# Router logits from the centred columns of the first norm, and one more head subtracted by ScalarE in the second group

## The chip, the cores and the metric

The kernel runs on one core of a Trainium2 chip. The metric is the device time of one execution in microseconds (us). The engines are TensorE (PE, its weight loads PEld), VectorE (DVE), ScalarE (ACT), GpSimd (POOL) and SyncE (SP), which issues DMA transfers.

## The reference

One layer of a transformer block on 32 sequences ("items") of 256 tokens and width 128, all in float32. What is computed, cut to what matters:

```
attention: 8 heads in 2 groups of 4, latent keys and values of width 32, causal softmax, then wo
a  = layer_norm(x + attention(x))                      # no gain or bias
n1 = layer_norm(a, g1, be1)
x2 = a + n1 + (n1 @ mix_w + mix_b)
n2 = layer_norm(x2, g2, be2)
p  = softmax(n2 @ router_w)                            # 8 experts
combine = the two largest p of each token
out = layer_norm(a + x2 + sum over the 2 experts of combine * (silu(n2 @ w1 + b1) @ w2 + b2))
```

(The last line follows the kernel's fusion: the residual of the attention block is kept in `x12`, the sum of the first norm's result `x1` and of `x2`.)

## The kernel before

The work has three stages. The attention stage goes over the 32 items. Its loop body `step(b)` holds work on several items at once: scores, softmax and values of item b and b + 1, output projection of b - 2, first norm and mixing of b - 3, router and second norm of b - 4. Items -2 to 11 are written out, items 12 to 27 run in a rolled loop of four items a turn (`in_fours`), and items 28 to 31 are written out again. The last steps of items 28 to 31 then stand in a hand-written order (the `end_` functions), which I call the tail. After it comes the feed-forward stage over 71 blocks of 256 rows gathered by expert, and a last stage that adds and normalises.

Each engine has its own program of these steps and they meet through semaphores; a `wait` holds the engine's queue at that place. So the order of the calls in `step` is the order on the engine.

Within one item TensorE does, in order: `scores` of group 1, `fill` 0 (it transposes the differences), keys and queries of the next item, `fill` 1, values, `fill` 2, then the transposes of x2 (`x2_to_columns`, L856) and of the centred rows (`centred_to_columns`, L836). I call this the first half. The second half is `scores` of group 0 of the next item, its three fills and values, then `values_and_logits` (logits L799, value product L803), `mixed` (L846), `project_out` and `x_to_columns`. `scores` lies in L711 to L721, `fill` in L736.

After the scores of a group VectorE takes the row maxima (L1243, L1244). The subtraction of the maxima is split by heads: `SUB_DVE = (2, 2)` gives VectorE two of the four heads of each group (L1253, L1255), and ScalarE does the others with two instructions a head (L1057). The next scores wait for both (`sub_dve`, `sub_act`), as they overwrite the same four banks. ScalarE also does the exponentials (L1047) and the copies out of the banks (L1067, L1073).

Four more banks are used in turn. `RING` names who takes them in what order, and `ring_free` waits for the last reader of a bank's earlier content.

The centred rows `cen` are transposed to `cenT`, and the product of `cenT` with `m1` (gain times mixing matrix plus identity) gives the mixed rows. VectorE makes x2 from them in `second_norm` (L1300):

```
x2 = mixed * rs1[1] + x1c          # rs1[1]: a scale of each token, x1c = x1 + c1
```

The logits come from x2: TensorE transposes x2, ScalarE copies that to `x2T`, TensorE multiplies by `rgc` (L799), and VectorE's `router` scales by `r2` and adds `rb` (L1278). On GpSimd, `first_roots` computes `rs1` by a power (L538) after `ve1` (L534, L535). It is followed by `x1` (L572) and `x1c` (L575). `cen` is L561 and `enqueue` sends the rows to the experts' queues (L528). `wait_apart` is a wait followed by an increment of a separate semaphore; all waits in GpSimd's attention code are of that kind.

Of the kernel before, what the change touches and what calls it, by code (L numbers as in the profile page):

```python
# [10 lines left out]
ALU = mybir.AluOpType  # L11
# [3 lines left out]
P = 128  # L15
# [4 lines left out]
GROUPS = 2  # L20
REP = HEADS // GROUPS
LAT = 32
# [3 lines left out]
SUB_DVE = (2, 2)  # L26
# [55 lines left out]
def build(nc, x, wq, wk_down, wv_down, wk_up, wv_up, wo, g1, be1, mix_w, mix_b, g2, be2, router_w, w1, b1, w2, b2, out):  # L82
# [21 lines left out]
    with ExitStack() as ctx:  # L104
# [7 lines left out]
        def sem(name):  # L112
# [24 lines left out]
        m1 = sb("m1", [P, P])  # L137
# [3 lines left out]
        rgc = sb("rgc", [P, EXPERTS])  # L141
# [53 lines left out]
        x2T = sb("x2T", [P, T], part=attention)  # L195
# [71 lines left out]
                 "a_dve a_pool b_pool ct_done ct_read m1_done b_dve x2t_done x2t_read lg_done lg_read z2_done "  # L267
# [22 lines left out]
        x2t_done, x2t_read, lg_done, lg_read = (S[n] for n in "x2t_done x2t_read lg_done lg_read".split())  # L290
# [20 lines left out]
        RING = ("f0 k q f1 pv f2 x2t ct", "f0 f1 pv f2 v m1 wvo xt")  # L311
# [5 lines left out]
        def end_bank(name):  # L317

            return {"x2t": R[1], "ranks": R[2], "lg": R[3], "ct": bank[0], "m1": bank[1], "wvo": bank[2],
                    "fold": bank[3]}[name]  # L320
# [10 lines left out]
        def readers(name, half, b):  # L331
# [3 lines left out]
            if name == "pv":  # L335
                return [(yl_read, b.shift(half - 1), 2, 2 - half)]
            sem, d, per, k = {
                "k": (k_read, 1, 1, 1), "q": (q_read, 1, 1, 1), "x2t": (x2t_read, -4, 1, 1),
                "ct": (ct_read, -3, 1, 1),
                "v": (v_read, 1, 1, 1), "m1": (b_dve, -3, B_DVE, 2), "xt": (xt_read, 2, 1, 1),  # L340
                "wvo": (a_dve, -2, A_DVE, 1)}[name]
# [126 lines left out]
        def _(pool):  # L468
# [64 lines left out]
            def first_roots(c):  # L533
# [3 lines left out]
                wait(pool, a_pool, c.n(A_POOL, 3))  # L537
                pool.tensor_tensor(rs1[:].rearrange("p k t -> p (k t)"), ve1[:].rearrange("p k t -> p (k t)"),  # L538
# [51 lines left out]
            def first_root(k):  # L590
                wait(pool, end_dve, at_end("ve1", k))
                pool.tensor_tensor(rs1[:].rearrange("p k t -> p (k t)"), ve1[:].rearrange("p k t -> p (k t)"),
                                   half_neg[:, 0:2 * QT], ALU.pow).then_inc(end_pool, 1)
# [63 lines left out]
        def _(pe):  # L657
# [133 lines left out]
            def values_and_logits(c, old, b):  # L791
                o = ring("v", 1, b)
                if c.exists() or old.exists():
                    ring_free(pe, "v", 1, b)
                if old.exists():
                    wait(pe, x2t_read, old.n(1, 1))
                    for t in range(QT):
                        at = 2 * GROUPS * LAT + t * EXPERTS
                        ins = mm(o[:, at:at + EXPERTS], x2T[:, t * P:(t + 1) * P], rgc[:], start=True, stop=True)  # L799
                    ins.then_inc(lg_done, 1)  # L800
                if c.exists():
# [37 lines left out]
            def mixed(c, b):  # L839
# [9 lines left out]
            def x2_to_columns(c, b):  # L849
                if not c.exists():  # L850
                    return
                o = ring("x2t", 0, b)
                ring_free(pe, "x2t", 0, b)
                wait(pe, b_dve, c.n(B_DVE, 2))
                for t in range(QT):
                    ins = tr(o[:, t * P:(t + 1) * P], x2[:, c.parity, t], ident[:])  # L856
                ins.then_inc(x2t_done, 1)
# [11 lines left out]

            def end_x2(k):  # L870
                o = end_bank("x2t")
                wait(pe, x2t_read, LAST[k].n(1))
                if k == 0:
                    wait(pe, b_dve, LAST[0].n(B_DVE, 2))
                else:
                    wait(pe, end_dve, at_end("x2", k))
                for t in range(QT):
                    ins = tr(o[:, t * P:(t + 1) * P], x2[:, LAST[k].parity, t], ident[:])
                ins.then_inc(x2t_done, 1)

            def end_logits(k):
                o = end_bank("lg")
                wait(pe, lg_read, LAST[k].n(1))
                wait(pe, x2t_read, LAST[k].n(1, 1))
                for t in range(QT):
                    ins = mm(o[:, t * EXPERTS:(t + 1) * EXPERTS], x2T[:, t * P:(t + 1) * P], rgc[:], start=True, stop=True)
                ins.then_inc(lg_done, 1)
# [10 lines left out]
            def end_mixed(k):  # L898
                o = end_bank("m1")
                if k > 1:  # L900
                    wait(pe, end_dve, at_end("x2", k - 1))
                wait(pe, ct_read, LAST[k].n(1, 1))
                for t in range(QT):
                    ins = mm(o[:, t * P:(t + 1) * P], cenT[:, t * P:(t + 1) * P], m1[:], start=True, stop=True)
# [13 lines left out]
            def step(b):  # L918
# [5 lines left out]
                if at == 0:  # L924
                    pe.wait_ge(set_act, 3)
                    pe.wait_ge(set_dve, SET_DVE)
                keys(b.shift(1), b)
# [4 lines left out]
                x2_to_columns(b.shift(-4), b)  # L932
# [7 lines left out]
                values_and_logits(b.shift(1), b.shift(-4), b)  # L940
# [8 lines left out]
            wait(pe, b_dve, LAST[0].n(B_DVE, 2))  # L949
            end_x2(0)  # L950
# [17 lines left out]
            end_x2(2)  # L968
# [727 lines left out]
```

## Time and profile before

| | |
|---|---|
| median of 3 runs | 814.78 us (813.42 to 815.6) |
| profiled execution | 815.32 us |
| its span in the trace | 813.3 us |
| TensorE, VectorE, ScalarE, GpSimd busy in the span | 85%, 76%, 64%, 59% |
| attention loop and what leads to it | up to about 440 us |
| tail | about 440 to 500 us |
| feed-forward stage and last stage | from about 500 us |

Busy shares are averages over stages with different limits; matmuls are pipelined and their ends are modelled, so that a busy TensorE need not be at its peak. The start times in the rows count from the start of the span.

### The profile page before, as it was taken

The numbers are of one execution on the slowest core, as the hardware profiler recorded it, in microseconds if no ns is written. First come the engines' busy times: TensorE is split into PE (matmuls) and PEld (weight loads), VectorE is DVE, ScalarE is ACT, GpSimd is POOL, SyncE is SP. The second block draws the span as 40 slices with busy tenths as digits, with TensorE's granted clock in tenths as the row PEclk, the third lists the DMA queues.
The fourth block names the chain that finished last, engine by engine and source line by source line (L and its number), as shares of the span: only waits on it lengthen the run. The fifth ranks groups of instructions, "written<-read, shape, count | busy, mean of one in ns | idle before, by whom it ended". The sixth has DMA issues, their size and how long they took to land.

```text
span 813.3 us, 28678 instructions
## 1 busy us (share of the span) xinstructions
PE 691.5 (85%) x8227; PEld 613.6 (75%) x8228; DVE 615.6 (76%) x2179; ACT 521.2 (64%) x1289; POOL 483.7 (59%) x700
## 2 busy tenths in 40 slices
PE   6799999999999999999996734999999999998000
PEld 5677888878887878787885733999999999998000
DVE  2546699889989989899987756677777777766685
ACT  2567777777777777777775132666666666664155
POOL 3004357777777777777777663455555555556475
PEclk9899999999999999999999555999999999999555
DMA  3014343522212121222212113222222222221585
GB/s 83 21 30 119 82 117 96 143 60 64 76 55 70 48 77 48 70 58 66 70 49 60 51 35 113 69 73 77 70 79 77 76 75 70 66 78 45 180 267 174
DMA packets 78075, 65.84 MB, mean 81 GB/s; under 512 B 20020, under 2 KB 64543, under 8 KB 78009
## 3 DMA queue, kind: packets, MB, share of 16 engines
q1 hardware_dynamic: 69368, 47.95, 21.9%
q0 software_dynamic: 8640, 17.06, 6.4%
q8 instruction: 34, 0.56, 0.3%
q14 instruction: 33, 0.26, 0.1%
HBM read 41.04 MB, written 24.84 MB: 81 GB/s over the span
## 4 chain that ended last, share of the span: by engine, by line
PE 49%; issue 15%; DVE 14%; POOL 13%; DMA 3%; ACT 2%; SPq 1%; DVEq 1%; POOLq 1%; ACTq 0%
PE bank L1015 16%; PE scores L1003 4%; PE scores L1004 4%; PE bank L736 4%; PE scores L1005 4%; POOL queue_scratch L528 4%; PE bank L751 2%; DVE negm L1244 2%; POOL r L647 2%; PE bank L991 2%; PE scores L711 2%; PE bank L755 2%; PE bank L777 2%; PE bank L787 2%; ACT diff L1057 1%
## 5 line engine op out<-in xcount | busy, mean ns | idle before, releaser
L631 POOL DMA_INDIRECT y_scratch<-yb,dest x142 | 137.9, 971 | 119.9 <-DVE gate_b L1624 94.8
L1171 ACT ACTIVATE hT<-scores,b_cur 128x256 f32<-128x256 f32 x284 | 111.3, 474 | 75.1 <-PE scores L1005 74.1
L1047 ACT ACTIVATE probsT<-bank 128x512 f32<-128x512 f32 x192 | 113.3, 609 | 44.5 <-PE bank L736 44.5
L1015 PE MATMUL bank<-w_sb,hT 128*128 x1136 | 138.3, 275 | 0.0
L1015 PEld LDWEIGHTS bank<-w_sb,hT 128*128 128x128 f32 x1136 | 132.3, 192 | 0.0
L736 PE MATMUL bank<-ident,diff 128*128 128x128 f32 x768 | 117.4, 283 | 2.1 <-ACT ys L1073 1.3
L1243 DVE TENSOR_REDUCE negm<-scores 128x4 f32<-128x1024 f32 x64 | 78.3, 1223 | 31.6 <-PE scores L721 30.1
L736 PEld LDWEIGHTS bank<-ident,diff 128*128 128x128 f32 x768 | 84.1, 142 | 21.4 <-issue 13.4
L1057 ACT ACTIVATE diff<-scores,negm 128x256 f32<-128x256 f32 (+1 forms) x256 | 86.9, 433 | 6.6 <-DVE negm L1244 6.5
L1003 PE MATMUL scores<-zT_hi,w_cur 128*128 128x256 f32 x284 | 86.7, 305 | 0.0
L528 POOL DMA_INDIRECT queue_scratch<-rows_all,slots x64 | 65.3, 1020 | 26.5 <-issue 20.4
L1004 PE MATMUL scores<-zT_lo,w_cur 128*128 128x256 f32 x284 | 80.8, 284 | 0.0
L1005 PE MATMUL scores<-zT_hi,w_cur 128*128 128x256 f32 x284 | 80.4, 283 | 0.0
L528 POOL DMA_INDIRECT queue_scratch<-stage,slots x64 | 64.8, 1012 | 24.7 <-issue 15.7
L1630 DVE CAST w_cur<-w_sb 128x512 fp32r x71 | 32.4, 457 | 51.0 <-issue 31.6
L751 PE MATMUL bank<-probsT,v_sb 128*32 128x256 f32 (+1 forms) x1024 | 66.6, 332 | 0.6 <-DVE logits L1278 0.4
L561 POOL TENSOR_TENSOR cen<-a_sb,mv 128x256 f32<-128x256 f32 x29 | 18.2, 628 | 81.8 <-DVE mv L1289 81.2
L755 PE MATMUL bank<-probsT,ones_col 128*32 128x256 f32 (+1 forms) x1024 | 65.0, 326 | 0.0
L1073 ACT COPY ys<-bank 128x512 f32<-128x512 f32 x64 | 38.6, 603 | 28.5 <-PE bank L755 28.5
L711 PE MATMUL scores<-k_sb,q_sb 32*128 32x256 f32 x512 | 45.7, 424 | 12.8 <-ACT diff L1057 10.6
L1004 PEld LDWEIGHTS scores<-zT_lo,w_cur 128*128 128x128 f32 x284 | 55.0, 194 | 0.0
L1003 PEld LDWEIGHTS scores<-zT_hi,w_cur 128*128 128x128 f32 x284 | 54.7, 193 | 0.4 <-ACT w_cur L1180 0.4
(226 smaller groups left out, 1699.0 us busy)
## 6 DMA issues: line engine op xcount, KB each, us to landing
xb<-queue_scratch SPq DMA_DIRECT2D x71, 132.0 KB, 2.1
rec_bc<-recips_scratch SPq DMA_DIRECT2D x128, 64.0 KB
yv<-y_scratch SPq DMA_DIRECT2D x32, 256.0 KB, 3.1
xq<-in_L_attn_x SPq DMA_DIRECT2D x32, 128.0 KB, 2.4
xr<-in_L_attn_x SPq DMA_DIRECT2D x32, 128.0 KB, 2.4
w_sb<-in_L_ffn_w SPq DMA_DIRECT2D x16, 256.0 KB
out<-o_sb SPq DMA_DIRECT2D x16, 256.0 KB, 2.5
y_scratch<-yb,dest POOLq DMA_INDIRECT x142
```

The lines of the kernel that those rows point to most:

```text
L528: pool.indirect_dma_start(out=queue_d, out_offset=bass.IndirectOffsetOnAxis(ap=slots[:, q.parity, k, t:t + 1], axis=0), in_=row, in_offset ...
L631: pool.indirect_dma_start(out=y_d, out_offset=bass.IndirectOffsetOnAxis(ap=dest[:, p, m:m + 1], axis=0), in_=yb[:, p, m, :], in_offset=Non ...
L736: ins = tr(o[:, r * P:(r + 1) * P], diff[:, g, r, at:at + P], ident[:])
L751: mm(o[LAT * r:LAT * (r + 1), at:T], v_sb[:, p, n, g, :], pt, start=first, stop=not first, skip_group_check=True)
L755: ins = mm(o[LAT * r:LAT * (r + 1), T + at:2 * T], ones_col[:], pt, start=False, stop=not first, skip_group_check=True)
L1003: mm(o, hi, zT_hi[:, p], start=True, stop=False)
L1004: mm(o, hi, zT_lo[:, p], start=False, stop=False)
L1005: ins = mm(o, lo, zT_hi[:, p], start=False, stop=True)
L1015: ins = mm(bank[4 + p][:, m * P:(m + 1) * P], hT[:, p, f, m * P:(m + 1) * P], w2_sb[:, bass.ds(e, 1), f, :].rearrange("p e d -> p (e d)"), ...
L1047: nc.scalar.activation(probsT[:, g, f].rearrange("p r k -> p (r k)"), ring(f"f{f}", g, c)[:], ACT.Exp).then_inc(exp_done, 1)
L1057: ins = nc.scalar.activation(diff[:, g, r, at:at + n], X[:, r, at:at + n], ACT.Identity, bias=negm[:, g, t, r:r + 1])
L1171: nc.scalar.activation(hT[:, p, f, :], bank[2 * p + f // 2][:, (f % 2) * BLOCK:(f % 2 + 1) * BLOCK], ACT.Silu, bias=b1_cur[:, p, f:f + 1]) ...
```

## The change

The logits are linear in x2, and x2 is linear in the mixed rows and the centred rows. So they can be computed from the centred columns `cenT` directly. The mixing matrix is widened from 128 to 144 columns: `m1`, `rgc`, and `m1r` = `m1` times `rgc`. The product then holds, beside the mixed rows, two groups of 8 numbers for each token. VectorE combines them:

```
pre0 = (cen @ m1r) * rs1[1] + c1r          # half_logits
pre  = (cen @ rgc) * rs1[0] + pre0         # all_logits
logits = pre * r2 + rb                     # finish_logits
```

The transposes of x2, the copy to `x2T` and the logits' own product go, with their semaphores and their ring place (it stays empty as `free`). `m1r` and `c1r` are computed once, in the first items, by two transposes, a copy and two products. ScalarE subtracts three of the four heads in group 1 and VectorE one. GpSimd waits for the last item's `pre` before it overwrites `rs1`, since `all_logits` reads it.

```diff
-SUB_DVE = (2, 2)
+SUB_DVE = (2, 1)
...
+        WIDE = P + 2 * EXPERTS
+        m1x = sb("m1x", [P, WIDE])
+        m1, rgc, m1r = m1x[:, 0:P], m1x[:, P:P + EXPERTS], m1x[:, P + EXPERTS:]
...
-        RING = ("f0 k q f1 pv f2 x2t ct", "f0 f1 pv f2 v m1 wvo xt")
+        RING = ("f0 k q f1 pv f2 free ct", "f0 f1 pv f2 v m1 wvo xt")
...
-                "v": (v_read, 1, 1, 1), "m1": (b_dve, -3, B_DVE, 2), "xt": (xt_read, 2, 1, 1),
+                "v": (v_read, 1, 1, 1), "m1": (pre_dve, -3, 2 * QT, 2 * QT), "xt": (xt_read, 2, 1, 1),
...
-            if name == "v":
-                found.append((lg_read, b.shift(-4), 1, 1))
...
                 wait(pool, a_pool, c.n(A_POOL, 3))
+                if c.shift(-1).exists():
+                    wait(pool, pre_dve, c.n(2 * QT))
                 pool.tensor_tensor(rs1[:].rearrange("p k t -> p (k t)"), ve1[:].rearrange("p k t -> p (k t)"),
...
-            def values_and_logits(c, old, b):
+            def value_columns(c, b):
                 o = ring("v", 1, b)
-                if c.exists() or old.exists():
+                if c.exists():
                     ring_free(pe, "v", 1, b)
-                if old.exists():
-                    wait(pe, x2t_read, old.n(1, 1))
-                    for t in range(QT):
-                        at = 2 * GROUPS * LAT + t * EXPERTS
-                        ins = mm(o[:, at:at + EXPERTS], x2T[:, t * P:(t + 1) * P], rgc[:], start=True, stop=True)
-                    ins.then_inc(lg_done, 1)
...
-                    ins = mm(o[:, t * P:(t + 1) * P], cenT[:, t * P:(t + 1) * P], m1[:], start=True, stop=True)
+                    ins = mm(o[:, t * WIDE:(t + 1) * WIDE], cenT[:, t * P:(t + 1) * P], m1x[:], start=True, stop=True)
...
-                x2_to_columns(b.shift(-4), b)
                 centred_to_columns(b.shift(-3), b)
...
-                values_and_logits(b.shift(1), b.shift(-4), b)
+                value_columns(b.shift(1), b)
+                if at == 0:
+                    o = ring("m1", 1, b)
+                    ring_free(pe, "m1", 1, b)
+                    tr(o[:, 0:P], m1, ident[:])
+                    tr(o[:, P:2 * P], c1[:], ident[:]).then_inc(set_pe, 1)
+                if at == 1:
+                    o = ring("m1", 1, b)
+                    ring_free(pe, "m1", 1, b)
+                    mm(o[:, 0:EXPERTS], cenT[:, 0:P], rgc, start=True, stop=True)
+                    mm(o[:, EXPERTS:2 * EXPERTS], cenT[:, P:2 * P], rgc, start=True, stop=True).then_inc(set_pe, 1)
...
-            end_x2(0)
...
-            end_logits(0)
             end_mixed(1)
             count_ranks(LAST_PAIRS[0], end_bank("ranks"))
-            end_x2(1)
-            end_logits(1)
             fold_b1(0)
...
-                d = b.shift(-4)
-                move(d, x2t_read, b, "x2t", 0, x2T[:], x2t_done, lg_done, d.n(1))
                 d = b.shift(-3)
                 move(d, ct_read, b, "ct", 0, cenT[:], ct_done, m1_done, d.n(1))
...
+            def finish_logits(c):
+                for t in range(QT):
+                    ins = v.scalar_tensor_tensor(logits[:, c.parity, t], pre[:, c.parity, t], r2[:, t:t + 1], rb[:],
+                                                 ALU.mult, ALU.add)
+                ins.then_inc(lg_read, 1)
+
+            def half_logits(c, o):
+                for t in range(QT):
+                    at = t * WIDE + P + EXPERTS
+                    v.scalar_tensor_tensor(pre0[:, t], o[:, at:at + EXPERTS], rs1[:, 1, t:t + 1], c1r[:],
+                                           ALU.mult, ALU.add).then_inc(pre_dve, 1)
+
+            def all_logits(c, o):
+                wait(dve, pre_dve, c.n(2 * QT, QT))
+                wait(dve, lg_read, c.n(1, -1))
+                for t in range(QT):
+                    at = t * WIDE + P
+                    v.scalar_tensor_tensor(pre[:, c.parity, t], o[:, at:at + EXPERTS], rs1[:, 0, t:t + 1], pre0[:, t],
+                                           ALU.mult, ALU.add).then_inc(pre_dve, 1)
...
-                    wait(dve, x2t_done, c.n(1, -1))
                     wait(dve, z2_done, c.n(1, -1))
+                    wait(dve, pre_dve, c.n(2 * QT))
                     o = ring("m1", 1, b)
+                    half_logits(c, o)
                     for t in range(QT):
-                        v.scalar_tensor_tensor(x2[:, c.parity, t], o[:, t * P:(t + 1) * P], rs1[:, 1, t:t + 1], x1c[:, t],
-                                               ALU.mult, ALU.add).then_inc(b_dve, 1)
+                        v.scalar_tensor_tensor(x2[:, c.parity, t], o[:, t * WIDE:t * WIDE + P], rs1[:, 1, t:t + 1],
+                                               x1c[:, t], ALU.mult, ALU.add).then_inc(b_dve, 1)
+                    all_logits(c, o)
```

The tail is changed alike: `end_x2` and `end_logits` go on TensorE, `end_x2` on ScalarE, and VectorE's `end_norm` has `half_logits` and `all_logits` around x2.

## Rows read from the trace of the kernel before

**Rows 1.** The page, parts 1 and 2: busy us by engine, granted clock in 40 slices

```profile
PE 691.5 (85%) x8227; PEld 613.6 (75%) x8228; DVE 615.6 (76%) x2179; ACT 521.2 (64%) x1289; POOL 483.7 (59%) x700
...
PEclk9899999999999999999999555999999999999555
```

**Rows 2.** Busy time by stretch: unrolled items, rolled loop (us, busy by engine, clock, DMA)

```profile
95.00:160.00 65.00, 64.73 (x946) 53.76 (x948) 57.28 (x177) 50.04 (x124) 41.39 (x68) 1.00 0.42 110
201.00:411.00 210.00, 205.78 (x3000) 169.62 (x2996) 189.90 (x586) 159.49 (x393) 158.41 (x249) 1.00 0.23 62
```

**Rows 3.** Order of time, TensorE, one unrolled item: start us, us, line, names, count

```profile
113.20 0.71 PE L711 MATMUL scores<-k_sb,q_sb 32*128 32x256 f32 x8
...
114.68 1.03 PE L777 MATMUL bank<-xT,wk_rep 128*128 128x256 f32 x4
115.54 1.03 PE L787 MATMUL bank<-xT,absq 128*128 128x256 f32 x4
...
118.87 0.38 PE L856 MATMUL bank<-ident,x 128*128 128x128 f32 x2
119.09 0.38 PE L836 MATMUL bank<-ident,cen 128*128 128x128 f32 x2
119.40 0.71 PE L711 MATMUL scores<-k_sb,q_sb 32*128 32x256 f32 x8
...
123.34 0.51 PE L799 MATMUL bank<-rgc,x2T 128*128 128x8 f32 x4
123.70 0.64 PE L803 MATMUL bank<-wkv_sb,xT 128*128 128x64 f32 x4
...
126.04 0.50 PE L711 MATMUL scores<-k_sb,q_sb 32*128 32x256 f32 x4
```

**Rows 4.** Order of time, ScalarE, the same item

```profile
117.09 0.60 ACT L1047 ACTIVATE probsT<-bank 128x512 f32<-128x512 f32 x1
117.58 1.36 ACT L1057 ACTIVATE diff<-scores,negm 128x256 f32<-128x256 f32 x4
118.79 0.62 ACT L1073 COPY ys<-bank 128x512 f32<-128x512 f32 x1
```

**Rows 5.** Order of time, ScalarE and TensorE, an early item

```profile
60.89 1.38 ACT L1057 ACTIVATE diff<-scores,negm 128x256 f32<-128x256 f32 x4
...
62.41 0.71 PE L711 MATMUL scores<-k_sb,q_sb 32*128 32x256 f32 x8 [0.62 <-ACT diff L1057]
...
68.39 0.71 PE L711 MATMUL scores<-k_sb,q_sb 32*128 32x256 f32 x8
```

**Rows 6.** Waits of TensorE in the rolled loop: us in total, times, longest

```profile
PE scores L711 <- ACT diff L1057: 3.5, 8, 0.6
```

**Rows 7.** Groups by line, GpSimd, rolled loop: busy us, mean ns, idle before

```profile
L538 POOL TENSOR_TENSOR rs<-ve,half_neg 128x4 f32<-128x4 f32 x16 | 16.7, 1043 | 2.9 <-POOL ve L535 2.9
...
L572 POOL TENSOR_TENSOR x<-cen,rs 128x256 f32<-128x256 f32 x16 | 11.0, 688 | 5.2 <-POOL rs L538 5.2
...
L561 POOL TENSOR_TENSOR cen<-a_sb,mv 128x256 f32<-128x256 f32 x16 | 10.1, 632 | 0.2
```

**Rows 8.** Groups by line and form, VectorE, rolled loop

```profile
L1253 DVE TENSOR_TENSOR diff<-scores,negm 128x512 f32<-128x512 f32 x32 | 22.1, 692 | 3.7
...
L1255 DVE TENSOR_TENSOR diff<-scores,negm 128x256 f32<-128x256 f32 x32 | 13.3, 415 | 0.0
...
L1278 DVE SCALAR_TENSOR_TENSOR logits<-bank,r,rb 128x8 f32<-128x8 f32 x32 | 5.6, 218 | 0.0
```

**Rows 9.** One line, VectorE, rolled loop: duration ns as minimum, median, maximum

```profile
L1367 DVE TENSOR_TENSOR picked<-first_hot,place x8: 195/514/612, 225.1 to 409.5; 128x32 f32<-128x32 f32 x8
```

**Rows 10.** Order of time in the tail, TensorE and VectorE

```profile
454.37 2.06 PE L914 MATMUL scores<-wvo,ylT 128*128 128x128 f32 x8
...
456.46 0.42 DVE L1473 TENSOR_TENSOR a_sb<-scores,xr 128x256 f32<-128x256 f32 x1 [0.54 <-PE scores L914]
```

More of the change, by code:

```diff
@@ L194, in build @@
         x2 = sb("x2", [P, 2, QT, D], part=attention)
-        x2T = sb("x2T", [P, T], part=attention)
+        pre0 = sb("pre0", [P, QT, EXPERTS], part=attention)
+        pre = sb("pre", [P, 2, QT, EXPERTS], part=attention)
         st2 = sb("st2", [P, QT, 6], part=attention)
@@ L868, in fold_b1 @@
                     ins.then_inc(fold_pe, 1)
[L870 to L887, printed above, removed]
             def end_centred(k):
@@ L947, in _ @@
             in_fours(pe, NB, step, **LAG)
-            wait(pe, b_dve, LAST[0].n(B_DVE, 2))
-            end_x2(0)
+            wait(pe, pre_dve, LAST[0].n(2 * QT, 2 * QT))
             values(LAST[3], 1, LAST[3].shift(1))
@@ L1098, in step @@
                 subtract(b.shift(1), 0)
+                if isinstance(b.group, int) and b.off == 0:
+                    wait(act, set_pe, 7)
+                    cp(cenT[:], ring("m1", 1, b)[:, 0:2 * P]).then_inc(set_act, 1)
                 d = b.shift(2)
@@ L1117, in end_choice @@
                 nc.scalar.activation(expd[:], shifted[:], ACT.Exp).then_inc(r_act, 1)
-            def end_x2(k):
-                d = LAST[k]
-                wait(act, x2t_done, d.n(1, 1))
-                wait(act, lg_done, d.n(1))
-                cp(x2T[:], end_bank("x2t")[:, 0:T]).then_inc(x2t_read, 1)
             def end_centred(k):
@@ L1271, in router @@
                 if c.exists():
-                    if b.shift(1).exists():
-                        wait(dve, v_read, b.shift(1).n(1, 1))
-                    wait(dve, lg_done, c.n(1, 1))
+                    wait(dve, pre_dve, c.n(2 * QT, 2 * QT))
                     wait(dve, b_pool, c.n(B_POOL, 3))
-                    for t in range(QT):
-                        at = 2 * GROUPS * LAT + t * EXPERTS
-                        ins = v.scalar_tensor_tensor(logits[:, c.parity, t], ring("v", 1, b)[:, at:at + EXPERTS],
-                                                     r2[:, t:t + 1], rb[:], ALU.mult, ALU.add)
-                    ins.then_inc(lg_read, 1)
+                    finish_logits(c)
+            def finish_logits(c):
[15 more added lines that the diff above has]
+                                           ALU.mult, ALU.add).then_inc(pre_dve, 1)
             def stats(src, st, mv, done, value):
@@ L1418, in step @@
                     setup_rest()
+                if isinstance(b.group, int) and b.off == 1:
+                    dve.wait_ge(set_pe, 8)
+                    o = ring("m1", 1, b)
+                    link(v.tensor_copy(m1r, o[:, 0:EXPERTS]))
+                    link(v.tensor_copy(c1r[:], o[:, EXPERTS:2 * EXPERTS]))
             in_fours(dve, NB, step, **LAG)
@@ L1462, in end_logits @@
                 c = LAST[k]
-                wait(dve, lg_done, c.n(1, 1))
                 wait(dve, end_pool, ROOTS.index(f"r2 {k}") + 1)
-                o = end_bank("lg")
-                for t in range(QT):
-                    ins = v.scalar_tensor_tensor(logits[:, c.parity, t], o[:, t * EXPERTS:(t + 1) * EXPERTS],
-                                                 r2[:, t:t + 1], rb[:], ALU.mult, ALU.add)
-                ins.then_inc(lg_read, 1)
+                finish_logits(c)
             def end_first(k):
```

51 lines of the change are left out of this document (20 added, 31 removed).

## The prediction, on record before the run

> **What bounds the kernel now.** I read the busy shares and the clock row of the page first, then the busy time by stretch, then the order of time on TensorE and ScalarE inside one item, then the groups of GpSimd and VectorE in the rolled loop, and last the tail behind the attention loop. TensorE is busy 85% of the span at a granted clock of 0.8 of full speed or more until the tail, where it is 0.5 [rows 1]. By stretch it is 64.73 of 65 us in the unrolled items before the loop, and 205.78 of 210 us in the loop itself, where VectorE has 189.90 and GpSimd 158.41 [rows 2]. The reader is to see that no engine is plainly alone: the share of TensorE falls from 99.6% to 98.0%, and VectorE's rises from 88% to 90%.
>
> One item of the unrolled part takes 126.04 - 113.20 = 12.84 us, in two halves: 6.20 us from the scores of group 1 (113.20) to the scores of the next item's group 0 (119.40), then 6.64 us to the next scores of group 1 (126.04). None of the rows between carries a wait, so TensorE sets that pace [rows 3]. In the loop an item takes 210 / 16 = 13.1 us, because 16 of the L538 fall in 210 us [rows 7], so something adds 0.3 us per item there. TensorE then waits at the scores in every second item, 8 times for 3.5 us, put down to ScalarE's subtraction [rows 6]. GpSimd on the other hand does not wait at all: L561, which needs VectorE's first statistics, stood idle 0.2 us in all 16 items. Its idle time is latency between its own steps (L538 after its own L535, L572 after its own L538) [rows 7]. I read this as GpSimd's chain being full in the loop. VectorE has no real wait either, but it holds time that can give: L1367 takes from 0.195 to 0.612 us for the same 32 elements [rows 9], so it is stretched by what GpSimd does beside it. That makes VectorE follow GpSimd's phase. The feed-forward stage after the loop is not touched.
>
> **The change, on TensorE.** Removed per item: the two transposes of x2 (L856), 119.09 - 118.87 = 0.22 us, and the four passes for the logits (L799), 123.70 - 123.34 = 0.36 us. Added: the mixing product has 144 columns instead of 128. Four passes of 256 columns are paced 115.54 - 114.68 = 0.86 us, so 16 columns more in four passes are 0.86 x 16/256 = 0.05 us [rows 3]. The wait on the ring before the value product loses its second condition. Alone this is 0.53 us less per item: 0.22 in the first half (6.20 to 5.98), 0.31 in the second (6.64 to 6.33).
>
> **The change, on ScalarE.** Removed: the copy to x2T, which lies after the subtraction of group 1. Added: one more head in that subtraction. The two heads now start at 117.58 and the next copy at 118.79, so a head costs 1.21 / 2 = 0.605 us, and the last piece ends at 117.58 + 1.36 = 118.94 [rows 4]. With three heads it ends at 119.55. The subtraction cannot start sooner: the exponential before it (L1047) started at 117.09, right when TensorE had filled its bank, and TensorE's part ahead of that is not changed. The scores of the next item's group 0 wait for this subtraction. How long after it shows where they do wait: a subtraction ended at 60.89 + 1.38 = 62.27 and the scores began at 62.41, 0.14 us later [rows 5]. That puts the scores at 119.55 + 0.14 = 119.69, which is 6.49 us after 113.20. TensorE wanted them at 5.98, so it stalls 0.51 us, and the half is 0.29 us longer than before. Queued behind the longer subtraction on ScalarE are the copy of ys and the exponential of f2; TensorE needs those only after the next scores, and the removed copy gives 0.25 us back. What is late next is therefore only the scores. Item: 6.49 + 6.33 = 12.82 us against 12.84. **The saving is spent, not kept.** Over the 8 items from the fourth to the loop that is 0 us; bounds: +0.05 a item to -0.1 a item, +0.4 to -0.8 us.
>
> **The first items.** The first four items have no x2 to transpose and no logits yet, so they lose without winning. There the scores start at 68.39, 5.98 us after 62.41 [rows 5]; with three heads it is 6.49, so +0.51. The items before it lack the two transposes of L836 as well, 0.22 us if paced like those of L856, so the same end of the subtraction costs them 0.51 to 0.73, and I take 0.6: 0.5 + 3 x 0.6 = +2.3 us. To this come the two transposes and four small passes of the new setup, once, about 0.22 + 0.36 = 0.6 us by the same rows as above, in a part where TensorE is full. Sum +2.9 us; bounds +1 (if the slack of TensorE before the group 1 scores takes some) and +4.
>
> **The loop.** There GpSimd sets the pace, and the change gives it one more wait per item, in front of the L538. One wait in front of an operation shows as 2.9 / 16 = 0.18 us (L538), two as 5.2 / 16 = 0.33 us (L572) [rows 7]. So +0.15 us an item; the lower bound is 0, if the wait is passed while something else runs, and I take 0.13. For 16 items of the loop and 4 after it that is +2.6 us, with bounds 0 and +3. TensorE with ScalarE would need 12.82 there, below 13.1 + 0.13, so it does not decide, but it does not help either.
>
> VectorE gets, per item: one head fewer to subtract in group 1. A 512 element piece takes 0.692 us and a 256 element one 0.415, so 1.08 ns an element: (256 + 128) elements less are -0.41 us. It gets four small operations on 8 elements more. One takes 0.218 us from issue to end [rows 8]; issued back to back they overlap, as two heads on ScalarE do, and I take 0.13 each, +0.53 us, the bounds being 0.10 and 0.218 (+0.40 to +0.87). The logits now read SBUF instead of a bank: 0. Net +0.12 us, bounds -0.01 to +0.46. The wait of the second pair on the first is passed while the two x2 operations run. Cover for this: the stretched time of L1367 and its like, up to 0.612 - 0.195 = 0.42 us each, shrinks when VectorE comes later. If that cover is gone, 20 items cost 20 x 0.12 = 2.4 us in place of, not on top of, the 2.6 us.
>
> A rule bears on the small operations. The Trainium skill, page "VectorE: DVE Perf Modes", section "The TRN2 errata", says that each VectorE instruction pays a fixed part however small it is, and gives 120 cycles plus one per element for a source in PSUM at 0.96 GHz. An estimate by that page is 128 / 0.96 = 133 ns each, 0.53 us for four, where the full duration of the row would give 0.87 us. A second rule, page "GPSIMD Engine Reference", section "Specifications", says that GpSimd shares its SBUF interfaces with VectorE and that VectorE's instructions with two SBUF inputs collide; the spread of L1367 in [rows 9] agrees.
>
> **The tail.** TensorE no longer has the transpose and logits steps between the last mixing products. The fold and the projection of item 30 stand in its queue behind the logits of item 29, and the projection starts at 454.37. VectorE's a_sb waited 0.54 us for it [rows 10], which is what can be won there. Against it VectorE pays the four small operations in each of three items, 0.53 us each, partly in waits of this kind. I take -0.3 us, bounds -1.5 and +1.5.
>
> **Sum.** 0 + 2.9 + 2.6 - 0.3 = +5.2 us. The profiled execution took 815.32 us for a span of 813.3; the median of the runs is 814.78, 0.54 below it. 815.32 + 5.2 - 0.54 = 820.0 us. What a measurement of this kernel can tell from no change is about 0.3%, 2.4 us.
>
> **Rivals.**
> *The saving is kept (faster).* If the third head on ScalarE is ready in time, because the subtraction starts before the point I gave or a head costs less, TensorE keeps 0.53 us in some 28 items: 815 - 14.8 = 800 us. It decides if the subtraction of three heads ends by 118.87, when the last transpose now begins. Against: 0.6 us is missing in [rows 4]. For: VectorE frees its part earlier, and the logits leave the way of the value product. A half of it gives 808. Chance 0.13, for 798 to 811.
>
> *Nothing seen.* The loop's pace is not that of GpSimd's waits, the extra wait is hidden, and the loss of the first items is partly given back in the tail: +1 us, 816. For: GpSimd's busy time is only 75% of the loop. Chance 0.24, for 812.4 to 817.2.
>
> *VectorE becomes the bound.* The four small operations cost 0.87 us and its waits on its own results are exposed, so that it gains 0.46 us an item beyond its cover in 24 items: +11 us, with the first items +14: 829 us. It decides when the net goes over the stretched time of about 0.4 us an item. Against: the x2 operations lie between the dependent pairs. Chance 0.13, for 824 to 832.
>
> *My forecast*, 820, own range 817 to 824. Chance 0.50. The third head decides early, GpSimd's wait in the loop.
>
> The range 809 to 825 leaves out most of the first rival and most of the third. Slower by over 0.3%: 0.50 + 0.13 = 0.63; within: 0.24; faster: 0.13.
>
> **What would show it.** In the profile after: in the unrolled items the two halves at about 6.5 and 6.3 us, with a wait of TensorE at the scores of group 0 on ScalarE's subtraction of about 0.5 us; before, that wait is absent. Halves of 5.98 and 6.33 would prove me wrong and the first rival right. In the first items the first half longer by 0.5 to 0.6 us. In the loop 13.2 us or a bit more an item, GpSimd's L538 with 0.33 us idle before it in place of 0.18, and GpSimd still never waiting for VectorE; if instead GpSimd waits for VectorE's statistics, VectorE has become the bound. On VectorE, four more operations of 0.22 us, the group 1 subtraction at 0.42 and 0.28 us, and a shorter stretch of L1367. The clock row should be that of before; another dip in the first tenth would add time for which I have no row.

## The result, and the profile after

The changed kernel takes 834.89 us, the median of 4 runs (830.89 to 838.59), against 814.1 us (812.48 to 815.6, 4 runs) beside it: ratio 1.0259, 95% interval 1.0213 to 1.0305. The forecast was 820.0 us with a range of 809 to 825. The sign was right, and the time lies 15 us above the forecast and 10 us outside the range. The profiled execution took 834.26 us for a span of 832.2.

First the page of the changed kernel, parts 1 and 2, which answers to [rows 1].

```profile
PE 683.8 (82%) x8041; PEld 600.3 (72%) x8042; DVE 618.1 (74%) x2309; ACT 529.9 (64%) x1322; POOL 484.2 (58%) x700
...
PEclk9999999999999989989999655899999999999555
```

No engine is busier as a share of the span, and four of the five rows are lower, so the time went into waiting. The clock row has two new dips ahead of the tail, an 8 where [rows 1] has a 9. Busy time by stretch answers to [rows 2].

```profile
95.00:160.00 65.00, 61.91 (x908) 50.30 (x912) 57.50 (x196) 51.31 (x131) 40.21 (x69) 1.00 0.43 115
201.00:411.00 210.00, 190.14 (x2683) 152.94 (x2676) 175.82 (x598) 150.95 (x378) 148.83 (x231) 0.96 0.21 59
```

In the unrolled items TensorE is idle 3.1 us of 65 in place of 0.3, about 0.55 us more an item, near the 0.51 foreseen. In the loop it is idle 20 us of 210, and VectorE, which now has more to do, is busy 14 us less than before. So the loop holds something that stops both. One unrolled item on TensorE answers to [rows 3]:

```profile
121.19 0.71 PE L716 MATMUL scores<-k_sb,q_sb 32*128 32x256 f32 x8 [0.45 <-ACT diff L1031]
...
127.48 0.71 PE L716 MATMUL scores<-k_sb,q_sb 32*128 32x256 f32 x8
...
133.98 0.71 PE L716 MATMUL scores<-k_sb,q_sb 32*128 32x256 f32 x8 [0.45 <-ACT diff L1031]
```

The halves are 127.48 - 121.19 = 6.29 us and 133.98 - 127.48 = 6.50 us, and the wait of 0.45 us that was not there before stands where it was forecast. ScalarE's side of it, against [rows 4], is the subtraction of three heads (two instructions each, so x6), 1.98 us in place of 1.36:

```profile
119.06 1.98 ACT L1031 ACTIVATE diff<-scores,negm 128x256 f32<-128x256 f32 x6
```

Now the waits in the loop, all engines, us in total, times and longest. [Rows 6] had 3.5 us for the scores, in 8 waits of at most 0.6.

```profile
PE scores L716 <- ACT diff L1031: 17.0, 18, 3.3
...
POOL cen L565 <- DVE mv L1268: 10.8, 3, 4.0
DVE negm L1208 <- issue: 10.1, 3, 3.4
ACT diff L1031 <- DVE negm L1209: 9.5, 7, 2.7
```

Each line is followed to the next: TensorE waits for ScalarE's subtraction, ScalarE for VectorE's maxima, GpSimd for VectorE's statistics. VectorE itself stands idle three times, up to 3.4 us, and waits for nothing that the profile shows (`issue`). The order of time on VectorE around one of them:

```profile
234.60 0.19 DVE L1322 TENSOR_REDUCE top_max<-logits 128x4 f32<-128x32 f32 x1
234.82 0.19 DVE L1323 TENSOR_TENSOR shifted<-logits,top_max 128x32 f32<-128x32 f32 x1
238.42 1.23 DVE L1208 TENSOR_REDUCE negm<-scores 128x4 f32<-128x1024 f32 x1 [3.41 <-issue]
```

Its branch at the end of the loop's body is recorded at 234.9, inside that gap. The loop runs four times, so it is taken three times, and there are three such gaps: 3.41, 3.44 and 3.21 us. The kernel before has 0.44 us at the same place. The DMA queues of both kernels from 240 to 380 us name what is moved there. First the kernel before, then the one after (packets, MB, share of 16 engines):

```profile
q1 hardware_dynamic: 10799, 5.72, 16.5%
q0 software_dynamic: 1423, 3.04, 6.2%
```

```profile
q1 hardware_dynamic: 9624, 4.97, 13.5%
q0 software_dynamic: 1216, 2.57, 5.4%
q14 instruction: 11, 0.09, 0.2%
```

The changed kernel fetches instructions all through the loop, 8 KB at a time, and two of these transfers (236.4 and 238.8 us) lie right behind the branch. TensorE waits 3.2 us for the scores behind the first gap, and after the three gaps its granted clock is 0.5 for 3.4, 6.8 and 6.8 us. The pairs of items that hold a gap take 30.2, 31.1 and 31.1 us; the pairs without one take 26.8.

In span the account is: item 4 starts 1.3 us later than before (76.0 against 74.7), items 4 to 11 take 1.0 us less, items 12 to 27 take 226.5 us in place of 209.8, which is +16.8, the next two +0.1, and what comes behind the start of item 30 takes +1.7 us. (An item starts here with its scores of group 1.) The sum is the 18.9 us between the spans.

### The profile page after: what moved, and what is told of

Its sections match the earlier page's. It is cut to its first block, busy times and chain, and to the rows that moved or that the text cites. A ratio compares the mean times of both kernels' runs of the same rounds, so it can differ in the third digit from the quotient of the medians.

```text
span 832.2 us, 28410 instructions
## 1 busy us (share of the span) xinstructions
PE 683.8 (82%) x8041; PEld 600.3 (72%) x8042; DVE 618.1 (74%) x2309; ACT 529.9 (64%) x1322; POOL 484.2 (58%) x700
## 4 chain that ended last, share of the span: by engine, by line
PE 43%; issue 16%; DVE 16%; POOL 13%; ACT 7%; DMA 3%; POOLq 1%; DVEq 1%; SPq 1%; ACTq 0%
PE bank L989 15%; ACT diff L1031 4%; PE scores L978 4%; PE scores L977 4%; PE scores L979 4%; POOL queue_scratch L530 3%; PE bank L741 3%; PE scores L716 2%; PE bank L965 2%; DVE negm L1209 2%; PE bank L756 1%; PE bank L792 1%; PE bank L782 1%; PE bank L760 1%; POOL rs L542 1%
## 5 line engine op out<-in xcount | busy, mean ns | idle before, releaser
L741 PE MATMUL bank<-ident,diff 128*128 128x128 f32 x768 | 120.6, 289 | 1.9 <-ACT ys L1047 1.9
L1031 ACT ACTIVATE diff<-scores,negm 128x256 f32<-128x256 f32 x320 | 107.3, 443 | 12.2 <-DVE negm L1209 12.2
L741 PEld LDWEIGHTS bank<-ident,diff 128*128 128x128 f32 x768 | 86.6, 144 | 21.1 <-issue 12.5
L530 POOL DMA_INDIRECT queue_scratch<-rows_all,slots x64 | 65.1, 1017 | 26.7 <-issue 18.5
L530 POOL DMA_INDIRECT queue_scratch<-stage,slots x64 | 65.6, 1025 | 24.7 <-issue 16.6
L716 PE MATMUL scores<-k_sb,q_sb 32*128 32x256 f32 x512 | 47.7, 439 | 34.3 <-ACT diff L1031 31.0
L1613 DVE CAST w_cur<-w_sb 128x512 fp32r x71 | 32.2, 453 | 50.7 <-issue 30.2
L756 PE MATMUL bank<-probsT,v_sb 128*32 128x256 f32 (+1 forms) x1024 | 68.6, 341 | 0.6 <-DVE pre L1258 0.3
L760 PE MATMUL bank<-probsT,ones_col 128*32 128x256 f32 (+1 forms) x1024 | 66.7, 333 | 0.0
L716 PEld LDWEIGHTS scores<-k_sb,q_sb 32*128 32x128 f32 x512 | 22.6, 189 | 48.0 <-issue 48.0
```

The source lines that it names most:

```text
L530: pool.indirect_dma_start(out=queue_d, out_offset=bass.IndirectOffsetOnAxis(ap=slots[:, q.parity, k, t:t + 1], axis=0), in_=row, in_offset ...
L716: mm(X[:, r, 0:T], q_sb[lat, p, g, P:T], k_sb[lat, p, g, :], start=True, stop=False, skip_group_check=True)
L741: ins = tr(o[:, r * P:(r + 1) * P], diff[:, g, r, at:at + P], ident[:])
L1031: ins = nc.scalar.activation(diff[:, g, r, at:at + n], X[:, r, at:at + n], ACT.Identity, bias=negm[:, g, t, r:r + 1])
```

## The experiments

### Where the loop lies in VectorE's program

VectorE's loop has 321 instructions before, from number 484 of its program to 804, and 342 after, from 529 to 870. (In the traces the first branch back is record 803 and 869 of VectorE, one lower, and it is one lower in the moved kernels too.) The first two kernels move each loop by waits that are met long before, in VectorE's setup; every two such lines compile to one instruction.

```diff
+            for _ in range(180):
+                dve.wait_ge(const_ready, 2)
```

> The kernel after with 90 waits that are already met added to VectorE's program far ahead of the rolled loop, in a stretch where it stands idle 6.8 us; the work is the same, only the place of the loop in VectorE's instruction stream moves, from instruction 529 to 619. Theory A (where the loop's body of 342 instructions lies in the stream decides whether VectorE fetches it anew at each turn): the three gaps of 3.4 us at the turns of the loop go, the items of 17.3 and 18.2 us become 13.4, so some 12 us less, about 822 us. Theory B (the body is simply too long at 342 instructions against 321 before): the gaps stay, 835 us. Theory C (the gap is a wait for another engine's data): the gaps stay.

> The kernel before with 62 waits that are already met, at the same place: its loop of 321 instructions starts at instruction 546 of VectorE's program and not 484. Theory A: gaps of 3.4 us appear at the turns of the loop in a kernel that has none of the change, some 12 us more, about 826 us. Theory B and C: no gaps, 814 to 815 us.

The changed kernel moved to 619 has no gap and takes 825.13 us; the kernel before moved to 546 has gaps of 3.14 to 3.35 us and takes 827.5. The first lost about 2 us at its start to the 90 waits themselves (first scores at 19.73 us against 17.79). So two more kernels laid the waits into two idle stretches.

> The changed kernel with its loop at the same place in VectorE's program as in the first shifted run, but with the 90 waits that only move it laid into two stretches in which VectorE is idle. Theory, the waits themselves cost that run about 2 us at its start and the gap at the turn depends on the place of the loop alone: no gap over 1 us at the turns, the pair of items at 26.7 us, the time 823 us. Rival, the waits of the first shifted run cost nothing: 825 us again. If the place isn't what counts, the gaps of 3.2 to 3.4 us return and the time is above 830 us.

> The kernel before with 130 waits more on VectorE ahead of the loop, so that its loop of 321 instructions begins at 614 of VectorE's program: at 484 it had no gap at the turn, at 546 it had gaps of 3.1 to 3.4 us. Theory, the loop's place against fixed borders of the program, 256 apart, decides: no gap over 1 us at the turns, and 814 to 817 us. Rival, any longer or later program brings the gaps: three gaps of over 3 us and 826 us or more.

Neither has a gap: 822.33 us for the changed kernel, 816.99 us for the one before. I took the borders to be 256 instructions apart, until a run made for another question (four small operations, below) had gaps of 4.1 to 4.2 us at 625 to 961, where by that reading there should be none. The transfers of that run fall where VectorE's program reaches 449, 705 and 961, and in others at 193, 321 and 577. Borders 128 apart, at 65 and so on, fit all of them: a loop that touches three stretches stays, one that touches a fourth is fetched again at every turn. Two kernels one wait apart and a third asked whether that is so.

> The changed kernel with 52 waits ahead of the loop, laid into idle stretches of VectorE, so that the loop of 342 goes from 581 to 922: inside the three stretches of 128 that begin at 577, 705 and 833. Theory: no gap, 822 us, as with 90 waits. Rival, the stretches of 128 are a misreading: gaps of 3 us and 830 us or more.

> The kernel before with 28 waits ahead of the loop: the loop of 321 goes from 512 to 832, the last instruction ahead of the border at 833. Theory: no gap, 814 to 817 us. Rival (a border anywhere else): gaps of 3 us at each turn, 825 us or more.

> The kernel before with 29 waits ahead of the loop, one more than the run beside it: the loop goes from 513 to 833, so its branch alone lies behind the border. Theory: three gaps of over 3 us and 825 us or more from that one instruction. Rival: a tie with the run beside it.

In the table each ratio is against the kernel before in the same round, whose median there was 812.7 to 814.1 us.

| kernel | VectorE's loop | borders inside | gap at the turn, us | median us | ratio to before |
|---|---|---|---|---|---|
| before | 484 to 804 | 577 705 | 0.4 | 814.1 | 1 |
| before, +28 | 512 to 832 | 577 705 | 0.4 | 817.14 | 1.0055 [1.0026, 1.0085] |
| before, +29 | 513 to 833 | 577 705 833 | 4.5 to 4.9 | 831.33 | 1.0234 [1.0194, 1.0273] |
| before, +62 | 546 to 866 | 577 705 833 | 3.1 to 3.4 | 827.5 | 1.0167 [1.0116, 1.0218] |
| before, +130 | 614 to 934 | 705 833 | 0.5 | 816.99 | 1.0029 [1.0007, 1.0051] |
| after | 529 to 870 | 577 705 833 | 3.2 to 3.4 | 834.89 | 1.0259 [1.0213, 1.0305] |
| after, +52 | 581 to 922 | 705 833 | 0.5 | 821.61 | 1.0119 [1.0077, 1.0161] |
| after, +90 | 619 to 960 | 705 833 | 0.4 | 822.33 | 1.0088 [1.0062, 1.0115] |
| before with small operations | 600 to 936 | 705 833 | 0.4 to 0.5 | 823.14 | 1.0127 [1.0096, 1.0158] |
| before with small operations | 625 to 961 | 705 833 961 | 4.1 to 4.2 | 833.1 | 1.0227 [1.019, 1.0265] |

One wait that is met at once, long before the loop, makes 831.33 - 817.14 = 14.2 us, because it pushes the loop's branch behind 833. That size is rough: there are 2 runs with 29 waits, and the 8 with 28 fall into two groups, 813.5 to 815.1 and 819.2 to 820.0. The order of time on VectorE at the first turn, with 28 waits and then with 29:

```profile
231.11 0.19 DVE L1346 TENSOR_TENSOR shifted<-logits,top_max 128x32 f32<-128x32 f32 x1
231.70 1.22 DVE L1247 TENSOR_REDUCE negm<-scores 128x4 f32<-128x1024 f32 x1 [0.40 <-issue]
```

```profile
230.82 0.19 DVE L1346 TENSOR_TENSOR shifted<-logits,top_max 128x32 f32<-128x32 f32 x1
235.65 1.22 DVE L1247 TENSOR_REDUCE negm<-scores 128x4 f32<-128x1024 f32 x1 [4.64 <-issue]
```

The place of the loop is shown as the cause, and the transfers that come and go with the gaps say that it is a fetch. Its size is 13.3 us between the changed kernel and the same kernel moved by 52, and 14.2 us between the two kernels one wait apart. In the profiled executions items 12 to 27 take 226.5 us against 213.5 in the first pair and 225.4 against 209.8 in the second. The kernel before moved by 62 has the gaps too, but its items 12 to 27 take only 218.6 us against 209.7: there one gap of three was followed by half clock. The gaps are longest where the branch alone lies behind a border (at 833 and at 961, 4.1 to 4.9 us) and shorter where 34 and 38 instructions do (3.1 to 3.4 us); why is open. What also stays open is why moving the kernel before without a gap costs anything: +28 and +130 are 4.4 and 3.6 us above the kernel before of their round in the medians, while the span of the profiled execution is 812.6 us with 28 waits against 813.3 without.

### The third head, and each part of the change alone

`SUB_DVE` says how many of four heads VectorE subtracts in each half. The first kernel undoes that part of the change (moved by 90, so without a gap), the second does it alone.

```diff
-SUB_DVE = (2, 1)
+SUB_DVE = (2, 2)
```

> As the first kernel, and with two heads on VectorE in both groups again, so ScalarE subtracts two and two. If ScalarE's third head is what held TensorE: the first half of an unrolled item falls from 6.50 us to 5.98 or a little over, the second stays at 6.3, about 0.45 us an item in the items up to the loop, 5 us for eleven of them; in the loop less than that, as GpSimd or VectorE needs 13.1 us or more there. About 816 us, or 5 to 7 us below the first kernel. If the loop too is held by ScalarE, 10 us or more below it. If VectorE is the bound in the loop, the added 0.4 us an item on it eats the gain there and the whole is 2 to 5 us below the first kernel.

> The kernel before with three heads of group 1 subtracted by ScalarE, nothing else. By the order of time the subtraction of group 1 then ends 0.6 us later and the first half of an unrolled item takes 6.5 us in place of 6.2 (5.9 in the first items), so +0.3 us an item and +0.6 in the first four: 4 to 5 us more up to the loop. In the loop TensorE has 0.3 us to spare an item, so little more: 818 to 821 us. A theory that VectorE is the bound in the loop gives a gain of 0.4 us there in each of 20 items, -8 us, against that loss: 811 us.

The changed kernel with two heads runs its items 3 to 5 in 5.98 + 6.30 us: TensorE's saving is there when ScalarE is not late. It does not last, even ahead of the loop: item 6 takes 6.81 + 7.83 us, and items 4 to 11 take 104.9 us against 104.0 with three heads. The kernel takes 824.29 us (1.0135, 1.0093 to 1.0176), not the 5 to 7 us below 825.13 that were expected, because in the loop a pair of items now takes 27.0 us. The kernel before with three heads on ScalarE has 6.50 + 6.64 us from item 4 on and takes 818.51 us (1.0049, 1.0028 to 1.0071). Its pair in the loop is 26.3 us against 26.2: twice 6.50 + 6.64, so there TensorE with ScalarE sets the pace, and VectorE's lighter load buys nothing. So the third head costs TensorE what was forecast, and in the changed kernel it gives VectorE room, 27.0 us a pair without it and 26.7 with it.

### What sets the pace of the loop

The forecast said GpSimd, because it never waits for VectorE there. Six kernels try this. The first gives GpSimd of the kernel before one more wait, ahead of the L538 of [rows 7]; the second moves its x12 sum into the idle time ahead of that line; the third takes the changed kernel (moved by 90) and doubles rs1, so that the new wait goes.

```diff
-        rs1 = sb("rs1", [P, 2, QT], part=attention)
+        rs1 = sb("rs1", [P, 2, 2, QT], part=attention)
...
-                if c.shift(-1).exists():
-                    wait(pool, pre_dve, c.n(2 * QT))
```

> The kernel before with one more wait of GpSimd ahead of the power that makes rs1, on a value that has long been reached. If GpSimd's own chain sets the pace of the rolled loop: the idle time before that power goes from 0.18 to 0.33 us, and each item of the loop grows by it, 26.2 to about 26.5 us for two items, 2 to 3 us in all, about 817 us. If VectorE or TensorE sets it: no change, 814 us.

> The kernel before with GpSimd's sum x12 moved in its queue between the two ve1 operations and the power, so that the power's wait is passed while the sum runs; no operation is added or taken away. If GpSimd's chain sets the pace of the loop: 0.15 to 0.18 us less an item there, 26.2 to 25.9 us for two items, down to the 25.7 us that TensorE needs: 2 to 3 us less, about 811.5 us. If another engine sets it: 814 us.

> The shifted kernel after (three heads on ScalarE in group 1) with rs1 in two buffers by parity, so that GpSimd needs no wait for the last item's logits. If GpSimd sets the pace of the loop: 26.7 us for two items becomes 26.4, about 3 us less than the 825 of the shifted kernel. If VectorE does: no change.

One more wait costs 1.004 (1.001 to 1.007), 815.71 us, and 0.13 us a pair, where GpSimd loses 0.2: its idle time ahead of the power is 4.5 us in 16 times in place of 2.9. The moved sum brings nothing (813.88 us, 1.0, 0.9978 to 1.0022). And with GpSimd's wait gone from the changed kernel the loop stays as it was, 26.8 us a pair against 26.7, and 823.96 us (1.0122, 1.0086 to 1.0158). GpSimd's groups in the loop, first of the changed kernel moved by 90, then with rs1 doubled:

```profile
L542 POOL TENSOR_TENSOR rs<-ve,half_neg 128x4 f32<-128x4 f32 x16 | 16.7, 1043 | 5.2 <-POOL ve L537 5.2
```

```profile
L540 POOL TENSOR_TENSOR rs<-ve,half_neg 128x4 f32<-128x4 f32 x16 | 16.7, 1043 | 2.9 <-POOL ve L537 2.9
...
L563 POOL TENSOR_TENSOR cen<-a_sb,mv 128x256 f32<-128x256 f32 x16 | 10.1, 629 | 0.6
```

The wait did what was forecast to GpSimd, 5.2 / 16 = 0.33 us in place of 0.18, and its removal gave that back; the pace of the loop stayed the same. The fourth kernel is the changed one with two heads on VectorE and the moved sum, the fifth and sixth load VectorE of the kernel before with four small operations an item that feed nothing:

> The shifted kernel with two and two heads, and with the sum x12 between the ve1 operations and the power, so that both waits ahead of the power are passed while the sum runs. If GpSimd sets the pace of the loop: 27.0 us for two items becomes 26.4, about 6 us less than the 824 of the kernel with two and two heads alone, 818 us. If VectorE does, which has 0.4 us an item more to do here than with three heads on ScalarE: no change, 824 us.

```diff
+                    for k in range(2):
+                        for t in range(QT):
+                            v.scalar_tensor_tensor(spare[:, k, t], o[:, t * EXPERTS:(t + 1) * EXPERTS],
+                                                   rs1[:, k, t:t + 1], rb[:], ALU.mult, ALU.add)
```

> The kernel before, with two heads on ScalarE in both halves and its own order, plus four VectorE operations of 8 elements an item that feed nothing, and with its rolled loop placed where the earlier runs showed no idle gap of VectorE at the turn. The added work is 4 x 0.13 to 0.22 us = 0.53 to 0.88 us of VectorE an item. Theory, VectorE sets the pace of the rolled loop: the pair of items goes from 26.2 us to 27.0 or more, 12 pairs' worth of items in the loop take about 5 to 10 us, the time is 820 to 826 us, while the unrolled items 3 to 5 stay at 12.84 us. Rival, GpSimd or TensorE sets it: the pair stays within 0.2 us of 26.2 and the time is 814 to 817 us.

> The kernel before with the four idle 8 element operations of VectorE an item, now with its loop of 337 at instruction 600 of VectorE's program instead of 625. The transfers of instructions in the traces come every 128 instructions of VectorE, at numbers 65, 193, 321 and so on; a loop that touches three such stretches had no gap so far, one that touches four had one, and the run before this touched a fourth with its last instruction alone (961). Theory: at 600 it touches three, no gap over 1 us, and the pair of items in the loop takes 27.0 to 27.1 us, as it did away from the gaps, against 26.2: time 819 to 822 us. If VectorE did not set the pace, the pair would be 26.2 and the time 814 to 816. If the loop's length of 337 is what brings the gaps, they stay and the time is 832 us or more.

Two heads and the moved sum: 820.62 us (1.0088, 1.0054 to 1.0122), pair 26.8. That is between the 818 expected if GpSimd set the pace and the 824 expected if VectorE did. Against two heads alone (824.29 us, pair 27.0) the moved sum brings 3.7 us in the medians, whose intervals overlap, and 1.4 us over the loop in the traces; so GpSimd's order is not indifferent when VectorE has this much to do. The small operations at 625 fell into the fetch (833.1 us, 1.0227, 1.019 to 1.0265), which spoils it for this question and made the borders plain. At 600 there is no gap, the unrolled items 4 and 5 stay at 6.20 + 6.64, and the loop's pair is 26.9 us against 26.2: 823.14 us (1.0127, 1.0096 to 1.0158). That is 1 us above the 819 to 822 expected. The loop accounts for 5.4 us; items 4 to 11 take 105.9 us against 104.5, so the added load slows some unrolled items too. VectorE's load sets most of the loop's pace, then. That fits its own record over three turns: the durations of its instructions in a pair of items sum to 26.8 us before, in a period of 26.3 (they overlap a little), 27.6 in 26.7 in the changed kernel moved by 90, and 28.2 in 26.9 with the small operations. Its instructions follow each other almost without a wait. Busy time in the loop, for the changed kernel moved by 52 and for the small operations at 600, in the columns of [rows 2]:

```profile
201.00:411.00 210.00, 196.38 (x2874) 158.70 (x2870) 190.03 (x643) 160.84 (x402) 156.85 (x246) 1.00 0.23 62
```

```profile
201.00:411.00 210.00, 202.13 (x2936) 165.76 (x2925) 190.80 (x634) 155.30 (x386) 158.24 (x242) 1.00 0.22 61
```

VectorE is at 190 us of 210 in both, as in [rows 2], though it was given more work an item. I read that as its full load here, where 90% looks as if 10% were left. TensorE falls from 205.78 to 196.38 and 202.13, so it is not the bound in either. No experiment took work off VectorE in the changed kernel beyond the third head, so the last word on what holds the pair at 26.7 us is argued and not shown.

## Why the prediction was wrong, point by point

**No term for the fetch: the step that failed.** The sum had TensorE, ScalarE, GpSimd, VectorE and the tail, and put the turns of the loop at nothing without giving a reason. The change makes VectorE's program 45 instructions longer ahead of the loop and 21 in it, and with that the loop touches a fourth stretch of 128. It costs 13 to 14 us, which is nearly all of the 15 us missed. The Trainium skill, page "Runtime: NRT & Kernel Launch", section "Instruction fetch mechanics", says that a taken branch whose target is outside the engine's present window of two pages must first fetch it; the gaps of 3.1 to 4.9 us agree. That section counts in pages of 256 instructions; here the transfers of VectorE are of 8 KB, one every 128 instructions, and the loop at 625 to 961 has gaps that borders 256 apart do not explain, so the measurement decides.

**The unrolled items: right.** 6.49 + 6.33 us forecast, 6.50 + 6.29 measured, with TensorE's wait 0.45 us for 0.51. The saving was spent in ScalarE, as said, and the run with two heads (5.98 + 6.30 in items 3 to 5) shows it by removing the cause.

**The first items: right for the third head, wrong for the setup.** At full clock the first halves of items 0 to 3 are 5.88, 5.88, 5.88 and 5.98 us in the kernel before (the first two read in the run with one more wait, as a stretch of half clock falls on them in the profile of before) and 6.50 each after, where the clock is full: +2.4 us for 2.3. The setup's 0.6 us was put in a part where TensorE is full, and that was wrong. Its transposes and products stand ahead of a wait of 1.06 us for ScalarE, which the kernel before has at the same place, and the second halves of items 0 and 1 are 6.29 to 6.30 us in both kernels:

```profile
34.02 0.28 PE L916 MATMUL bank<-ident,m1x 128*128 128x128 f32 x1
...
35.98 0.71 PE L716 MATMUL scores<-k_sb,q_sb 32*128 32x256 f32 x8 [1.06 <-ACT diff L1031]
```

So the setup cost nothing. The scores of item 0's group 1 come 0.7 us later in the changed kernel, but that is the clock: it is granted in full from 21.6 us on, in the kernel before from 17.1, and in the changed kernel moved by 52 from 16.6, where these scores come 0.2 us earlier than before. Of all this only 1.3 us shows at item 4, because the profile of before had one more stretch of half clock ahead of it, worth 1.7 us.

**The loop without the fetch: the size near, the reason wrong.** A pair of items takes 26.6 to 26.7 us against 26.2 to 26.3, by where the pair is counted from, which is +0.2 to +0.25 us an item for a forecast of +0.13. I put it on GpSimd's extra wait; the kernel with rs1 doubled shows that this wait costs nothing there, and the small operations show that most of it is VectorE's load. To read an engine that waits for no other as full was right for VectorE and wrong for GpSimd: GpSimd's idle time between its own steps was time in which nobody needed it sooner. In the kernel before GpSimd counts a little: one wait there was worth 0.13 us a pair. The rival that VectorE becomes the bound had the mechanism, and was too dear: its 0.46 us an item was 0.25 at most.

**VectorE's sum.** The subtraction fell as forecast (0.42 and 0.28 us pieces), and the four small operations took 0.22 us each from issue to end in the median, 0.13 at least. The cover was hardly drawn on. Counting instructions such as L1367 against the shortest of their form in any run, they are stretched by 1.35 us a pair before and by 1.28 in the changed kernel moved by 52, 1.2 moved by 90 and 0.9 unmoved. The first of them, 0.514 us in the median of [rows 9], is 0.484 us in the kernel moved by 52, so the shorter stretch that was forecast is small, and it pays for little. That GpSimd causes this stretch was not tested.

**The tail: -0.3 forecast, +1.3 to +1.7 measured** from the start of item 30 to the end (398.3 us before, 400.1 after, 399.7 and 399.8 in moved ones). The other kernels with the tail of before scatter from 396.4 to 401.3, so no cause can be named from this.

**The sum.** Against the kernel before moved likewise, the changed one without the gap is 821.61 - 817.14 = 4.5 us slower (52 and 28 waits) and 822.33 - 816.99 = 5.3 us slower (90 and 130 waits). Against the kernel before unmoved, in the same rounds, it is 8.9 us slower both times. The forecast's terms made 5.2. That this lies near the first two figures is in part luck. From the spans, the changed kernel moved by 52 is 5.4 us longer than before, with +2.0 up to item 4 for a forecast of 2.9, -1.6 in items 4 to 11 for 0 (the kernel before lost time in items 10 and 11 in that execution), +3.8 in the loop for 2.1, and +1.3 behind item 30 for -0.3: errors both ways that cancel. The place of the loop was worth over twice the whole sum.

## What to carry to other kernels

Where a kernel has a rolled loop, an edit has one cost that no operation shows: it moves and lengthens the loop in each engine's program. Count the instructions ahead of the loop and in it per engine, look for transfers of instructions inside the loop and for idle time of one engine at each turn that nothing explains, and, if they are there, move the loop by a few waits before judging the edit. An engine with no waits and 90% busy can be full; test it by adding work to it, not by reading idle times of another. And where the parts of a sum can be read one by one, check each: a total that comes out right can hold errors that cancel.

## What the runs showed of the hardware

- VectorE fetches instructions in 8 KB transfers, one every 128 instructions of its program. A loop of 321 to 342 instructions ran without fetching when it touched three such stretches (six places), and stood 3.1 to 4.9 us at every turn when it touched four (four places), twice for its branch alone.
- Ten of twelve gaps of VectorE of 3 to 5 us, in which TensorE came to wait, were followed by a stretch of TensorE at a granted clock of 0.5, 3.4 or 6.8 us long; in the kernel before moved by 62 only the last of three was. Such stretches of 3.4 us also come in the first items, in other places in kernels that are alike there, and each costs 1.7 us (a half of 7.56 us in place of 5.88).
- Waits that are met at once are not free when nothing covers them: 90 of them in one place delayed the first scores by about 2 us (19.73 against 17.79), while the same 90 in two idle stretches of VectorE did not (17.84).
